# First block of a two-layer graph network kernel: loads reordered, GpSimd without arithmetic there, two buffers of normalized rows, moments in four batches, bias added per block

## Chip, cores and metric

The kernel runs on one core of one Trainium2 chip. The metric is the device time of one execution in microseconds (us), lower is better. The engines are named TensorE (PE), VectorE (DVE), ScalarE (ACT), GpSimd (POOL) and SyncE (SP, which here only queues DMA loads and stores).

## What is computed

There are 4096 nodes with 128 features each, a dense 4096 x 4096 matrix `adj` (mostly zeros, treated as dense), and two layers, all in float32:

```python
h  = maximum(layernorm(x), 0)                       # rows of 128
def branch(v, W, b, eps):                           # v is h or x2
    ax = adj @ v
    t = ax + (1 + eps) * ax                         # (2 + eps) * ax
    for i in range(3): t = relu(t @ W[i].T + b[i])
    return t
x0 = x + concat(branch(h, W1, b1, eps1), branch(x2, W2, b2, eps2)) @ Wm.T + bm

h2   = maximum(layernorm(x0), 0)
node = h2 @ N1                                      # 16 coefficients a row
y    = sum over k of node[:, k] * (h2 @ N2[k])      # 16 products of 128 x 128
out  = x0 + relu(adj @ y + node @ b)
```

## The kernel before

**Exact products.** float32 products are made of three faster ones: each operand is split into `hi` (rounded by a copy to the type float32r) and `lo` (the value less `hi`), and `hi*hi + hi*lo + lo*hi` is accumulated (L797, L798, L799, the function `exact`). ScalarE makes the `hi` parts (activation with Copy), another engine the `lo` parts by a subtraction.

**Tiling.** The result rows are taken in 8 blocks of 512. For a block, `adj` comes in 16 chunks of 128 x 1024 (512 KB), each covering two tiles of 128 source rows. A chunk goes through a ring of 8 raw slots and a ring of 4 split slots: `adj_hi_part` (ScalarE, L419), `adj_lo_part` (VectorE, L585), then 6 products of 128x512 for `h` and 6 for `x2`. In the first pass (8 blocks) `adj` is multiplied with `h` and `x2`; in the second pass with `y`. Each block's later work (three layers, merge, normalization, transposes, 16 pair products a tile, `node_work`) is laid over the chunks of the next block at fixed chunk numbers (`FIRST_PASS`, `SECOND_PASS`, `LAG`); `plan` turns lists of (chunk, step) into the order of each engine. There is no dynamic order: each engine runs its list, and waits on semaphores.

**The first block** (block 0 of the first pass) has extra work. While its 16 chunks are multiplied, the `h_hi`, `h_lo`, `x2_hi` and `x2_lo` of all 32 tiles are made, in 8 groups of four tiles (512 columns); products of chunk c need group c // 2. For `h`:

- VectorE takes the statistics of x (`x_halves`, L591), then the moments of a batch of groups (`x_moments`, `row_moments`) with seven small instructions, ScalarE takes the square root (`root`, L430), and VectorE the reciprocal, one Newton step and the shift (`x_scale`, `row_scale`). Before, the batches are groups 0-1, 2-3 and 4-7.
- Groups 1 to 4 are normalized by ScalarE (`normalize_x`, L490), groups 0, 5, 6 and 7 by VectorE (L632, through `normalize`). All go through one buffer `normed`, so a group waits until `h_lo` of the group before has been made.
- ScalarE makes `h_hi` (L496), VectorE `h_lo` (L711).

For `x2`, ScalarE makes `x2_hi` (L479) from a slot of `x2_raw` (four slots, lying in the tile `prod`), and GpSimd makes `x2_lo` (L339). In the trace's names `x_hi` and `x_lo` stand for these. GpSimd also adds the bias `bm` to x (in place, into `y`, L334: `add_bm`), one group of four tiles at a time, from x2 group 5 on, and makes `pair_lo` (L359) from the weights `pair_w`, which are loaded into `prod` once all x2 groups are done. `add_residual` (L648) later adds the merged result to that sum, block by block.

**Loads.** SP's queue has, in this order: x groups 0 and 1, chunk 0, x2 group 0, chunks 1 and 2, x2 group 1, x groups 2 and 3, chunks 3 and 4, x2 group 2, chunk 5, x2 group 3, x groups 4 to 7, and then chunks 6 to 15 with x2 groups 4 to 7 between them. x and x2 lie row by row in memory, so each row of 512 bytes is a piece of its own. The small weights are issued from GpSimd's queue behind its first subtraction.

**TensorE in the first block** runs the x2 products of chunks 0 and 1, then their h products, and from chunk 2 on x2 then h of each chunk; the last chunk has h first. Block 1 starts with the h products of its first chunk, behind `act_hi` of block 0's h branch (`take_acc`: ScalarE copies the sum out of the accumulator twice, L433 and L435, behind three `adj_hi` of block 1).

## Time and profile before

| | |
|---|---|
| median of three runs | 741.25 us (740.78 to 742.12) |
| the profiled execution: its own time | 741.12 us |
| its span, first to last instruction | 739.4 us |
| mean granted TensorE clock | 0.991 |
| TensorE busy | 697.1 us (94%) |
| VectorE busy | 544.5 us (74%) |
| ScalarE busy | 378.8 us (51%) |
| GpSimd busy | 256.5 us (35%) |
| DMA | 150.81 MB, mean 204 GB/s |

Times in the trace are counted from the span's start. A row of a timeline gives the start, the time that the instruction (or the run of `xN` merged ones) took, the engine, the line, the operation, the tiles written and read, and in brackets how long the engine had been idle before and what released it. The granted clock is a share of TensorE's full 2.4 GHz. Busy time of an engine does not say that it bounds the kernel; idle time of TensorE, and who ends it, says more.

### The profile page before, as it was taken

How to read it: one execution, taken by the hardware profiler on the slowest of the kernel's cores; microseconds unless marked ns; L12 is line 12 of the kernel's file. 1: busy time of each engine (PE TensorE's matmuls, PEld its weight loads, DVE VectorE, ACT ScalarE, POOL GpSimd, SP SyncE). 2: the span in 40 equal slices, each digit the busy share in tenths (PEclk: the TensorE clock that was granted, in tenths of full speed). 3: DMA queues.
4: the chain of work that ended last, by engine and by line, in shares of the span. 5: the costliest groups of instructions: out<-in, count | busy, mean ns of one | idle time of the engine just before them, and what ended most of it. 6: DMA issues, size and time to landing. Idle time of an engine off the chain costs nothing.

```text
span 739.4 us, 10583 instructions
## 1 busy us (share of the span) xinstructions
PE 697.1 (94%) x3090; PEld 563.0 (76%) x3090; DVE 544.5 (74%) x718; ACT 378.8 (51%) x485; POOL 256.5 (35%) x214
## 2 busy tenths in 40 slices
PE   3987999999999999999999999999799899999997
PEld 2766888788778878877887887788578668888885
DVE  6899565965666586566658657565988889999996
ACT  4756642543363254336325433642575367877774
POOL 3266007503900750390085049008636910000000
PEclk9999999999999999999999999999999999999999
DMA  8929552445154244515514451583589699999960
GB/s 289 351 79 338 170 171 87 144 150 188 48 182 169 83 153 154 175 57 184 169 72 165 146 171 58 192 288 115 177 289 379 216 303 408 400 383 391 381 252 29
DMA packets 53507, 150.81 MB, mean 204 GB/s; under 512 B 5088, under 2 KB 17408, under 8 KB 53360
## 3 DMA queue, kind: packets, MB, share of 16 engines
q1 hardware_dynamic: 51984, 145.77, 56.6%
q0 software_dynamic: 1504, 4.81, 1.7%
q8 instruction: 8, 0.13, 0.1%
q14 instruction: 11, 0.09, 0.0%
HBM read 144.27 MB, written 6.29 MB: 204 GB/s over the span
## 4 chain that ended last, share of the span: by engine, by line
PE 75%; DVE 13%; issue 4%; ACT 3%; POOL 3%; DMA 1%; DVEq 0%; POOLq 0%; SPq 0%; ACTq 0%
PE bank L797 23%; PE bank L799 22%; PE bank L798 22%; DVE adj_lo L585 7%; DVE normed L632 2%; PE bank L853 2%; POOL psums L382 2%; PE bank L842 2%; ACT adj_hi L419 1%; PE bank L839 1%; PE bank L840 1%; PE bank L867 1%; DVE act_lo L641 1%; DMA adj_raw<-adj_t 1%; POOL psums L378 1%
## 5 line engine op out<-in xcount | busy, mean ns | idle before, releaser
L585 DVE TENSOR_TENSOR adj_lo<-adj_raw,adj_hi 128x1024 fp32r<-128x1024 f32 x208 | 284.3, 1391 | 60.7 <-ACT adj_hi L419 55.5
L419 ACT ACTIVATE adj_hi<-adj_raw 128x1024 fp32r<-128x1024 f32 x160 | 168.9, 1061 | 175.1 <-PE bank L799 168.3
L797 PE MATMUL bank<-adj_hi,h_hi 128*128 128x512 f32 x512 | 206.4, 403 | 10.7 <-DVE adj_lo L585 6.4
L799 PE MATMUL bank<-adj_hi,h_lo 128*128 128x512 f32 x512 | 201.6, 394 | 0.0
L798 PE MATMUL bank<-adj_lo,h_hi 128*128 128x512 f32 x512 | 200.6, 392 | 0.0
L672 DVE TENSOR_TENSOR prod<-bank,node 128x512 f32<-128x512 f32 x128 | 85.2, 689 | 63.9 <-PE bank L799 60.1
L797 PEld LDWEIGHTS bank<-adj_hi,h_hi 128*128 128x128 f32 x512 | 97.0, 190 | 37.1 <-DVE h_lo L754 5.6
L797 PE MATMUL bank<-adj_hi,x_hi 128*128 128x512 f32 x256 | 103.6, 405 | 19.7 <-POOL x_lo L339 12.3
L799 PEld LDWEIGHTS bank<-adj_hi,h_lo 128*128 128x128 f32 x512 | 96.8, 189 | 21.8
L798 PEld LDWEIGHTS bank<-adj_lo,h_hi 128*128 128x128 f32 x512 | 97.2, 190 | 19.6
L382 POOL TENSOR_TENSOR psums<-psums,prod 128x512 f32<-128x512 f32 x64 | 103.6, 1619 | 5.5
L799 PE MATMUL bank<-adj_hi,x_lo 128*128 128x512 f32 x256 | 102.8, 402 | 0.0
L798 PE MATMUL bank<-adj_lo,x_hi 128*128 128x512 f32 x256 | 102.8, 401 | 0.0
L369 POOL DMA_DIRECT2D x_kept<-x_new x8 | 4.5, 558 | 256.6 <-ACT node L465 256.6
L797 PEld LDWEIGHTS bank<-adj_hi,x_hi 128*128 128x128 f32 x256 | 48.9, 191 | 32.6 <-issue 12.3
L585 DVE TENSOR_TENSOR adj_lo<-more_raw,adj_hi 128x1024 fp32r<-128x1024 f32 x48 | 58.8, 1226 | 6.3
L425 ACT ACTIVATE adj_hi<-more_raw 128x1024 fp32r<-128x1024 f32 x48 | 51.2, 1067 | 14.1 <-PE bank L799 14.1
L799 PEld LDWEIGHTS bank<-adj_hi,x_lo 128*128 128x128 f32 x256 | 48.8, 191 | 12.2
L798 PEld LDWEIGHTS bank<-adj_lo,x_hi 128*128 128x128 f32 x256 | 49.1, 192 | 10.9
L425 ACT ACTIVATE adj_hi<-adj_raw 128x1024 fp32r<-128x1024 f32 x48 | 50.0, 1060 | 12.7 <-PE bank L799 12.7
L378 POOL TENSOR_TENSOR psums<-prod 128x512 f32<-128x512 f32 x32 | 44.0, 1375 | 24.2 <-DVE prod L672 22.1
L433 ACT ACTIVATE act_f<-bank,small 128x512 f32<-128x512 f32 x48 | 33.0, 691 | 37.3 <-PE bank L842 37.3
(90 smaller groups left out, 705.0 us busy)
## 6 DMA issues: line engine op xcount, KB each, us to landing
adj_raw<-adj_t SPq DMA_DIRECT2D x208, 512.0 KB, 4.2
more_raw<-adj_t SPq DMA_DIRECT2D x48, 512.0 KB, 6.3
y<-x SPq DMA_DIRECT2D x8, 256.0 KB, 8.1
prod<-x SPq DMA_DIRECT2D x8, 256.0 KB, 9.4
x_kept<-x_new POOLq DMA_DIRECT2D x8, 256.0 KB, 2.5
node_b_kept<-node_b_new POOLq DMA_DIRECT2D x8, 256.0 KB, 3.0
x<-x_kept SPq DMA_DIRECT2D x8, 256.0 KB, 4.1
node_b<-node_b_kept SPq DMA_DIRECT2D x8, 256.0 KB, 4.6
```

What stands on the lines that cost most here:

```text
L378: nc.gpsimd.tensor_tensor(psums[:], prod[:, 0], prod[:, 1], ALU.add).then_inc(sum_step, 1)
L382: nc.gpsimd.tensor_tensor(psums[:], psums[:], prod[:, q], ALU.add).then_inc(sum_step, 1)
L419: nc.scalar.activation(adj_hi[:, c % RING, :], adj_raw[:, c % RAW_RING, :], ACT.Copy).then_inc(hi_ready, 1)
L425: nc.scalar.activation(adj_hi[:, c % RING, :], long_ring(c), ACT.Copy).then_inc(hi_ready, 1)
L433: nc.scalar.activation(act_f32[:, br, :], source, func, **affine).then_inc(act_f32_ready[br], 1)
L585: nc.vector.tensor_tensor(adj_lo[:, c % RING, :], adj_raw[:, c % RAW_RING, :] if raw is None else raw, adj_hi[:, c % RING, :].bitcast(F32) ...
L632: done = nc.vector.tensor_scalar(normed[:, j, :], rows[:, tiles.start + j, :], mean[:, col], rstd[:, col], ALU.subtract, ALU.mult)
L672: nc.vector.tensor_tensor(prod[:, q], pair_acc[q][:].rearrange("p (k f) -> p k f", k=QK), coef, ALU.mult).then_inc(prod_done, 1)
L797: nc.tensor.matmul(acc, hi, right_hi, start=start, stop=False)
L798: nc.tensor.matmul(acc, hi, right_lo, start=False, stop=False)
L799: return nc.tensor.matmul(acc, lo, right_hi, start=False, stop=stop)
L842: nc.tensor.matmul(mlp_acc[br][:], square_hi[:, w], act_lo[:, br, :], start=False, stop=True).then_inc(mlp_done[br], 1)
```

## The change

- The host lays x and x2 out by partition, so that a load of a group has one piece of 2 KB (x2) or 4 KB (x, two groups at once) for each partition.
- SP's queue is put in a new order; `square_w` and `merge_w` are issued there ahead of chunk 8, and `pair_w` comes in four quarters into the x2 slots as they become free.
- GpSimd has no arithmetic in the first block. `x2_lo` and `pair_lo` are made by VectorE.
- All eight groups are normalized by ScalarE, in two buffers in turn (`normed` and `x0_new`).
- Moments and scales are taken in four batches of two groups.
- The bias is added per block by VectorE, one chunk ahead of `add_residual`, in all eight blocks.
- TensorE's first two chunks take the products with `adj_hi` ahead of those with `adj_lo`.
- The `pair_hi` copies are made at chunk 15 of the first block.

```diff
-    BATCHES = (range(0, 2), range(2, 4), range(4, BLOCKS))
+    BATCHES = tuple(range(g, g + 2) for g in range(0, BLOCKS, 2))
...
+        normed_x = [normed, x0_new]
...
+            def load_x(n):
+                sp.dma_start(y[:, batch_tiles(n), :], x[:, batch_tiles(n), :]).then_inc(x_in[n], 16)
...
+            def load_pair(n):
+
+                sp.wait_ge(x2_lo_ready, BLOCKS - QUARTERS + n + 1)
+                sp.dma_start(x2_raw[:, n, :], pair_w[:, n * BLOCK:(n + 1) * BLOCK]).then_inc(pair_in[n], 16)
 
             load_x(0)
+            load_x2(0)
+            load_chunk(0, 0)
+            load_chunk(0, 1)
+            load_x2(1)
             load_x(1)
...
             load_chunk(0, 2)
+            load_chunk(0, 3)
+            load_x2(2)
+            load_chunk(0, 4)
             load_x(2)
...
             load_chunk(0, 5)
             load_x2(3)
...
+            load_x(3)
+            load_chunk(0, 6)
+            load_chunk(0, 7)
+            sp.dma_start(square_raw, square_w).then_inc(square_in, 16)
+            sp.dma_start(wm, merge_w).then_inc(merge_in, 16)
+            for c in range(RAW_RING, CHUNKS):
+                if c % 2 == 0:
+                    load_x2(c // 2)
+                slot_free(0, c)
                 load_chunk(0, c)
...
+            for n in range(QUARTERS):
+                load_pair(n)
...
-            def add_bm(g):
-
-                pool.wait_ge(normed_ready, g + 1)
...
-            for g in range(BLOCKS):
-                pool.wait_ge(x2_hi_ready, g + 1)
-                slot = x2_raw[:, g % QUARTERS, :].rearrange("p (t d) -> p t d", t=TILES)
-                nc.gpsimd.tensor_tensor(x2_lo[:, tiles_of(g), :], slot, x2_hi[:, tiles_of(g), :].bitcast(F32),
-                                        ALU.subtract).then_inc(x2_lo_ready, 1)
...
+            pool.dma_start(small[:], small_w).then_inc(small_in, 16)
+            pool.dma_start(basis[:], basis_w).then_inc(basis_in, 16)
...
             def normalize_x(g):
 
                 sc.wait_ge(shift_ready, BATCH_OF[g] + 1)
-
-                sc.wait_ge(h_lo_ready, g)
+                if g >= 2:
+
+                    sc.wait_ge(h_lo_ready, g - 1)
...
+            work = plan([(0, lambda: root(0, batch_tiles(0))), (1, lambda: x2_hi_part(1)), (1, lambda: h_hi_part(0)),
+                         (2, lambda: h_hi_part(1)), (3, lambda: root(1, batch_tiles(1))), (3, lambda: x2_hi_part(2)),
+                         (4, lambda: h_hi_part(2)), (5, lambda: x2_hi_part(3)), (5, lambda: h_hi_part(3)),
+                         (6, lambda: root(2, batch_tiles(2))), (7, lambda: x2_hi_part(4)), (7, lambda: h_hi_part(4)),
+                         (9, lambda: x2_hi_part(5)), (9, lambda: h_hi_part(5)), (10, lambda: root(3, batch_tiles(3))),
+                         (11, lambda: x2_hi_part(6)), (11, lambda: h_hi_part(6)),
+                         (13, lambda: x2_hi_part(7)), (13, lambda: h_hi_part(7)), (14, square_hi_part),
+                         (15, aux_weights)] + [(15, lambda n=n: pair_hi_part(n)) for n in range(QUARTERS)])
+            x2_hi_part(0)
...
+                ve.wait_ge(bm_added, b + 1)
...
+            def add_bm(b):
+                t = bass.ds(b * TILES, TILES)
+                bm = rows[:, 0:D].rearrange("p (o d) -> p o d", o=1).to_broadcast([P, TILES, D])
+                nc.vector.tensor_tensor(y[:, t, :], y[:, t, :], bm, ALU.add).then_inc(bm_added, 1)
...
+                            + [(LAG + at["merge"] - 1, lambda: add_bm(b)),
+                               (LAG + at["merge"], lambda: add_residual(b)),
...
-            work = plan([(0, lambda: x_scale(0)), (0, lambda: normalize_x(0)),
...
-                         (9, eps_plus_2), (12, lambda: normalize_x(7)), (10, lambda: normalize_x(6)), (8, lambda: normalize_x(5)), (11, lambda: h_lo_part(6)),
-                         (12, square_lo_part), (13, lambda: h_lo_part(7))])
+            work = plan([(1, lambda: x2_lo_part(1)), (1, lambda: h_lo_part(0)), (1, lambda: x_halves(2)),
+                         (2, lambda: x_halves(3)), (2, lambda: x_moments(1)), (2, lambda: h_lo_part(1)),
+                         (3, lambda: x_scale(1)), (3, lambda: x2_lo_part(2)), (4, lambda: x_halves(4)),
+                         (4, lambda: h_lo_part(2)), (5, lambda: x2_lo_part(3)), (5, lambda: x_halves(5)),
+                         (5, lambda: x_moments(2)), (5, lambda: h_lo_part(3)), (6, lambda: x_scale(2)),
+                         (7, lambda: x2_lo_part(4)), (7, lambda: x_halves(6)), (8, lambda: h_lo_part(4)),
+                         (9, lambda: x_halves(7)), (9, lambda: x2_lo_part(5)), (9, lambda: x_moments(3)),
+                         (10, lambda: h_lo_part(5)), (10, lambda: x_scale(3)), (11, lambda: x2_lo_part(6)),
+                         (12, lambda: h_lo_part(6)), (13, lambda: x2_lo_part(7)), (14, lambda: h_lo_part(7)),
+                         (14, square_lo_part), (15, eps_plus_2)]
+                        + [(15, lambda n=n: pair_lo_part(n)) for n in range(QUARTERS)])
             x_halves(0)
             x_halves(1)
+            x2_lo_part(0)
             x_moments(0)
+            x_scale(0)
             for c in range(CHUNKS):
                 adj_lo_part(0, c, held=c >= RING)
                 for step in work.get(c, []):
                     step()
-            ve.wait_ge(bm_added, BLOCKS)
+            ve.wait_ge(normed_ready, BLOCKS)
+            ve.wait_ge(pair_lo_ready, QUARTERS)
...
+            def first_chunk_x2(c):
+
+                tiles = [(k, slice(n * BLOCK, (n + 1) * BLOCK)) for n, k in enumerate(range(2 * c, 2 * c + 2))]
+                pe.wait_ge(hi_ready, c + 1)
+                pe.wait_ge(x2_hi_ready, 1)
+                for k, cols in tiles:
+                    nc.tensor.matmul(acc_x2[:], x2_hi[:, k, :], adj_hi[:, c, cols], start=(k == 0), stop=False)
+                pe.wait_ge(x2_lo_ready, 1)
...
+                pe.wait_ge(lo_ready, c + 1)
...
+            first_chunk_x2(0)
+            first_chunk_x2(1)
             first_block_h(0)
             first_block_h(1)
```

## Rows read from the trace of the kernel before

**Rows 1.** the profile page, busy time by engine: us (share of the span) xinstructions

```profile
PE 697.1 (94%) x3090; PEld 563.0 (76%) x3090; DVE 544.5 (74%) x718; ACT 378.8 (51%) x485; POOL 256.5 (35%) x214
```

**Rows 2.** busy time by stretch; five engines, clock, DMA share, GB/s

```profile
12.30:16.50 4.20, 4.20 (x10) 3.01 (x11) 4.13 (x10) 2.66 (x5) 3.15 (x6) 1.00 1.08 374
12.30:70.70 58.40, 50.96 (x194) 39.60 (x194) 54.73 (x95) 36.30 (x59) 33.54 (x25) 0.94 0.77 270
44.00:47.50 3.50, 3.49 (x9) 2.72 (x10) 3.50 (x5) 1.90 (x3) 2.47 (x2) 0.52 0.00 0
60.70:64.50 3.80, 3.80 (x10) 3.00 (x11) 3.80 (x3) 2.72 (x5) 3.51 (x2) 0.57 1.03 419
```

**Rows 3.** timeline of TensorE: start, us, line, tiles, idle before and its releaser

```profile
12.30 0.77 PE L797 MATMUL bank<-adj_hi,x_hi 128*128 128x512 f32 x1 [12.30 <-POOL x_lo L339]
...
44.01 0.70 PE L797 MATMUL bank<-adj_hi,x_hi 128*128 128x512 f32 x1 [3.38 <-DVE adj_lo L585]
...
54.00 0.40 PE L797 MATMUL bank<-adj_hi,x_hi 128*128 128x512 f32 x1
54.23 0.40 PE L798 MATMUL bank<-adj_lo,x_hi 128*128 128x512 f32 x1
...
60.70 0.50 PE L797 MATMUL bank<-adj_hi,x_hi 128*128 128x512 f32 x1 [3.75 <-DVE adj_lo L585]
...
70.78 0.50 PE L797 MATMUL bank<-adj_hi,h_hi 128*128 128x512 f32 x1
```

**Rows 4.** timeline of VectorE and GpSimd, from 38.9 and from 58.3 us

```profile
38.90 3.92 DVE L632 TENSOR_SCALAR normed<-y,stat 128x128 f32<-128x128 f32 x4
42.74 1.21 DVE L585 TENSOR_TENSOR adj_lo<-adj_raw,adj_hi 128x1024 fp32r<-128x1024 f32 x1
...
39.98 2.50 POOL L334 TENSOR_TENSOR y<-y,rows 128x512 f32<-128x512 f32 x2
...
58.36 2.28 DVE L585 TENSOR_TENSOR adj_lo<-adj_raw,adj_hi 128x1024 fp32r<-128x1024 f32 x1
```

**Rows 5.** groups by line, 0 to 60 us; busy us and mean ns

```profile
L419 ACT ACTIVATE adj_hi<-adj_raw 128x1024 fp32r<-128x1024 f32 x16 | 16.7, 1045 | 6.8 <-DMA adj_raw<-adj_t 6.8
...
L591 DVE BATCH_NORM_STATS2 halves<-y 128x6 f32<-128x128 f32 x32 | 6.8, 279 | 3.5 <-DMA y<-x 3.5
L490 ACT ACTIVATE normed<-y,stat 128x128 f32<-128x128 f32 x16 | 6.6, 484 | 2.1 <-DVE stat L700 2.1
...
L479 ACT ACTIVATE x_hi<-prod 128x512 fp32r<-128x512 f32 x8 | 4.9, 617 | 0.0
L711 DVE SCALAR_TENSOR_TENSOR h_lo<-normed,h_hi 128x512 fp32r<-128x512 f32 x7 | 4.8, 688 | 2.8 <-ACT h_hi L496 2.8
```

**Rows 6.** DMA at the start; last two columns: DMA share, GB/s

```profile
2.00:4.00 2.00, 0.00 (x0) 0.00 (x0) 0.12 (x1) 0.36 (x2) 0.00 (x0) 1.00 0.93 260
4.00:7.00 3.00, 0.00 (x0) 0.00 (x0) 2.21 (x13) 0.00 (x0) 0.00 (x0) 1.00 0.76 191
7.00:10.00 3.00, 0.00 (x0) 0.00 (x0) 0.53 (x3) 1.28 (x3) 0.00 (x0) 1.00 1.04 395
```

**Rows 7.** timeline of ScalarE and VectorE: first chunk, row scales, a subtraction

```profile
8.72 1.06 ACT L419 ACTIVATE adj_hi<-adj_raw 128x1024 fp32r<-128x1024 f32 x1 [6.35 <-DMA adj_raw<-adj_t]
...
34.70 0.24 DVE L619 RECIPROCAL stat<-stat 128x16 f32<-128x16 f32 x1
...
35.70 1.22 DVE L585 TENSOR_TENSOR adj_lo<-adj_raw,adj_hi 128x1024 fp32r<-128x1024 f32 x1
...
74.26 1.29 DVE L641 TENSOR_TENSOR act_lo<-act_f,act_hi 128x512 fp32r<-128x512 f32 x2
```

**Rows 8.** timeline around the residual sum, third block and last

```profile
158.39 0.69 DVE L648 TENSOR_TENSOR x_new<-bank,y 128x512 f32<-128x512 f32 x1 [2.46 <-PE bank L853]
...
545.79 0.68 DVE L648 TENSOR_TENSOR x_new<-bank,y 128x512 f32<-128x512 f32 x1
...
552.73 0.66 PE L860 MATMUL bank<-ident,normed 128*128 128x128 f32 x4 [1.44 <-DVE normed L632]
```

118 lines of the change are left out of this document (33 added, 85 removed).

## The prediction

> **What bounds the kernel now.** I read the page first: TensorE is busy 94% of the span [rows 1], so the rest of the kernel is paid in matrix products and only what is idle, or slow, on TensorE can be won. Of the 42.3 us in which it is not busy, 12.3 lie before its first product [rows 3] and 7.4 (58.40 less 50.96) in the stretch from there to 70.7 [rows 2]: nearly half in a tenth of the span. So I cut that part into stretches and read the timeline of TensorE in it. The reader is to see four things.
>
> - Nothing is multiplied before 12.30 us, when the first x2_lo of GpSimd is there [rows 3].
> - The first ten products fill 4.20 us [rows 2]; later ones follow each other every 0.23 us (54.00 and 54.23) [rows 3]. The same slow pace comes back behind each long gap: the granted clock is 0.52 from 44.0 and 0.57 from 60.7 [rows 2], that is mostly the 1.2 GHz level, and ten products there need 3.80 us where 2.3 would do: 1.5 us too much.
> - TensorE waits 3.38 us before 44.01 and 3.75 us before 60.70, both for VectorE's adj_lo [rows 3].
> - Block 1 begins at 70.78 [rows 3]. The 192 products of block 0 at 0.232 us are 44.5 us, so from 12.30 they could be done at 56.8. The block loses 13.9 us: some 7.4 in the two gaps (a little more than the idle time shown, as the next product was due before the last one ended), 4.8 to the slow pace (4.20 less 2.3, 3.50 less 2.1, 3.80 less 2.3 [rows 2]), the rest in small waits.
>
> Why VectorE is late there: the four normalizations of 128x128 take 3.92 us while GpSimd runs its two additions of bm [rows 4]; four such bare instructions cannot be that long by size (a group of four statistics of the same size takes 0.86 us on it: 6.8 us over 8 [rows 5]). adj_lo too takes 2.28 us beside GpSimd and 1.21 us without [rows 4]. In 58.4 us VectorE is busy 54.73 and GpSimd 33.54 [rows 2]: the two stretch each other, and ScalarE waits for `normed` in turn.
>
> **The change, part by part.** From 70.78 on the program of TensorE is the same; so the gain is how much earlier block 1 can begin, less what the moved bm costs later.
>
> 1. *Loads.* Before, chunk 0 could be taken at 8.72 us [rows 7], behind two x loads. The rate was 260 GB/s, then 191, then 395 [rows 6]: some 3 us go by before the queues run fully. Now x(0) (0.52 MB), x2(0) (0.26) and chunk 0 (0.52) come first, in rows of 4 and 2 KB. With a start at 2.0 us, 0.6 MB moved by 5.0 and near 390 GB/s from 6.5, and, assumed, 0.6 us from the last byte until an engine can go: x(0) at 5.3, x2(0) at 6.2, chunk 0 at 7.7, chunk 1 at 9.1, x(1) at 10.9, chunk 2 at 12.2. Bounds: as before in the same bytes (chunk 0 at 8.7), or no slow start at all (6.4); I take the middle. Behind that every load is over 1 us ahead of its use.
> At this place a rule bears. The first 2 us, nearly all in 512-byte packets, ran at 260 GB/s [rows 6], against 395 later. The Trainium skill (DMA: Bandwidth & Descriptors, Specifications) puts the least transfer for line rate at 512 B; by that the longer rows give nothing and the start would be some 0.7 us later (0.52 MB at 260 against 395 GB/s), the time then 729.3. The mix of sizes and a cold start are not separable in those rows.
>
> 2. *Unit costs without GpSimd.* VectorE: adj_lo 1.22, of which the next instruction overlaps 0.08 (3.92 after 38.90 is 42.82, and adj_lo starts at 42.74 [rows 4]); a group of statistics 0.8 [rows 5]; a 512-column subtraction 0.65 (1.29 for two [rows 7]); h_lo 0.69 [rows 5]; row scales with shift 1.0 (34.70 to 35.70 [rows 7]); the moments, a like run of small instructions, 1.0 too. ScalarE: adj_hi 1.04, the 512-column copy 0.62, a normalization of four tiles 1.65 (6.6 over 4) [rows 5]. x2_lo and pair_lo have no row on VectorE; the bounds are act_lo's 0.65 and h_lo's 0.69 on the same shape.
> VectorE up to adj_lo(15): 16 x 1.22, 8 x 0.85, 4 x 2.0, 8 x 0.69, 8 x 0.65, square_lo 0.9, that is 46 us, 43 with the overlap. ScalarE: 16 x 1.04, 8 x (0.62 + 1.65 + 0.62), roots, square, small weights, that is 42 us. TensorE: 44.5 + 1.9 for the slow first products + 0.5 for the basis, 46.9 us. No engine can hide another by much; the order decides, so it has to be walked.
>
> 3. *The walk.* VectorE: x_halves 5.3 to 6.9, x2_lo(0) 7.5, moments 8.5. ScalarE: adj_hi(0) 7.7 to 8.75, root 8.85. TensorE begins at 8.8 with the four products that need no adj_lo. VectorE: scales to 9.9, adj_lo(0) to 11.1, adj_lo(1) 12.2. ScalarE: adj_hi(1) 10.1, normalize(0) from 10.6 to 12.25, h_hi(0) 12.9, so h_lo(0) is there at 13.6 and h(0) begins about 14.3; h(1) ends at 17.5. Then adj_lo(3) 19.1, adj_lo(6) 28.75 against TensorE free at 28.6, adj_lo(9) 36.0, scales(3) 41.1, adj_lo(12) 45.7 against 45.9, adj_lo(14) 50.4, adj_lo(15) 53.0 against 54.2. TensorE, at 2.78 us a chunk, ends block 0 at 57.0: all waits after 18 us add up to a few tenths, so no gap is long enough to bring the slow pace back.
> What is late next is ScalarE: from scales(3) at 41.1 it has its work without a break (two groups, five adj_hi, square, aux weights, four pair_hi, three adj_hi of block 1, then act_hi of the h branch), and this ends at 57.5. Block 1 begins at 57.5 instead of 70.78: 13.2 us won. The four pair_hi and pair_lo are moved in ahead of adj_hi and adj_lo of block 1; pair_lo ends near 56 and adj_lo(16) near 57, just covered. If that cover is gone, up to 1.3 us show.
>
> 4. *SP's queue.* Square_w and merge_w are now before chunk 8 (0.5 MB, 1.3 us), and SP waits for x2_lo(g-4) ahead of x2 and for adj_lo(c-8); both are five or more chunks ahead. The last pair load waits for x2_lo(7) at 48.0, and block 1's chunks queue behind it; they are wanted at 53.4. Hidden, cover some 2 us. The three small loads of GpSimd start at 1.7 us and are wanted after 30.
>
> 5. *bm per block.* Eight additions of 128x512 at 0.65 to 0.69 us. In seven blocks VectorE stands idle 2.46 us right after it, before x_new [rows 8]: hidden; without that idle time they would cost 4.8 us together. In the last block x_new begins at 545.79 without any wait and TensorE then waits 1.44 us for `normed` [rows 8]: there the addition is on the path, 0.65 us, once. The bounds are 0 and 0.65; I take 0.65.
>
> 6. *Two buffers for normalized rows, four batches, the early products with x2_hi*: they cost one more set of moments and scales (2 us of VectorE, in the sum above) and what they give is in the walk.
>
> Sum: 13.2 - 0.65 = 12.5 us. The profiled execution took 741.1 us with a span of 739.4, the median of the three runs is 741.25, so there is no difference to carry: 741.1 - 12.5 = 728.6 us.
>
> **The rivals.**
> - *ScalarE and VectorE wait for each other in turn* (chance 0.14). Each group goes VectorE, ScalarE, VectorE, and both queues are fixed; the walk leaves only tenths between adj_lo and TensorE. If each of the last six groups slips by the unhidden length of a normalization less its slack, about 1 us, the gain is 6 us less: 734.6. For it: VectorE has 43 us of work in 48 us. Against it: the walk already has these waits in it. The skill (Perfetto Trace Analysis, Optimizing Scalar/DVE Operations) says that moving work between GpSimd and VectorE might not help, as they share a read port; that is this outcome in its mild form.
> - *The loads and waits give all that they can* (0.12): the DMA starts at its full rate and TensorE is never held: chunk 0 at 6.4, first product at 7.5, and 7.5 + 46.9 = 54.4; with act_hi behind it block 1 begins at 55: 726.
> - *The long instructions were not GpSimd's doing* (0.04). Then VectorE's two-input work, 31 us of the 46, stays at 2.28 / 1.22 and adds 27 us; block 1 begins near 83 (adj_lo(15) at 80, one chunk more): 12 us later than now, about 754. It is slower than now once adj_lo(15) comes after 67.3 us, 14 us later than walked, that is once VectorE's sum passes 57 us. Against it: 3.92 and 1.21 us stand side by side in the same stretch, and only GpSimd's work differs. The skill (SBUF — State Buffer, Who interferes with whom) has a VectorE instruction with two SBUF inputs contend with a GpSimd one that reads SBUF; the trace agrees, 2.28 against 1.21 us.
> - *The stall only moves*, because act_hi or block 1's chunks come much later than walked and the slow pace returns there (0.05): 3.5 + 1.5 us back, on top of slips: 736 to 739.
>
> **How the numbers follow.** The forecast has 0.65. From 726.0 (the second rival) to 733.0 (two thirds of the first): this leaves out the deep part of the first rival and the last two. About 0.2% (1.5 us) is what a measurement can tell here; every case but the third is over it: faster 0.95, same 0.01, slower 0.04.
>
> **What would show it.** The first product at 8 to 9.5 us; no 128x128 or 128x1024 instruction of VectorE beyond 1.25 us in block 0; no wait of TensorE over 1.5 us between 15 and 57 us and a granted clock near 1 there; block 1 at 55 to 61 us; the third block's x_new still with idle time before it; from block 1 on the same lengths as now. It is wrong if TensorE shows a gap above 3 us again, if VectorE's busy time in block 0 is over 50 us, or if a block after the first becomes longer.

## The result and the profile after

The changed kernel takes 733.07 us (median of four runs, 732.75 to 734.9), the kernel before 741.05 in the same runs (740.78 to 742.12): a ratio of 0.9895, 95% interval 0.9876 to 0.9914, so faster by about 1%. The forecast was 728.6, with a range of 726.0 to 733.0. The direction was right; 8.0 us are won where 12.5 were forecast, and the time lies just above the range.

The page of the changed kernel (in its lines, `adj_hi` is L396, `adj_lo` L557, `add_residual` L621, `add_bm` L630, `exact` L786 to L788):

```profile
span 731.5 us, 10619 instructions
...
PE 696.6 (95%) x3090; PEld 561.5 (77%) x3090; DVE 540.2 (74%) x734; ACT 385.4 (53%) x502; POOL 222.7 (30%) x192
```

Busy time by stretch, columns as in [rows 2], which this answers:

```profile
8.90:12.30 3.40, 3.11 (x7) 2.02 (x8) 2.96 (x7) 2.17 (x5) 0.00 (x0) 1.00 1.03 416
12.30:58.50 46.20, 45.66 (x189) 35.82 (x187) 40.40 (x98) 40.66 (x73) 0.00 (x0) 1.00 0.77 295
540.80:548.20 7.40, 6.78 (x28) 5.29 (x29) 7.00 (x14) 4.83 (x6) 0.00 (x0) 0.77 0.99 392
```

TensorE is busy 45.66 us of the 46.20 that remain of block 0, GpSimd does nothing there, and the clock is fully granted: both gaps of [rows 3] and the slow pace behind them are gone. The third row is new: near the end of the kernel the clock is 0.77.

The timeline of TensorE shows where:

```profile
8.90 1.22 PE L884 MATMUL bank<-adj_hi,x_hi 128*128 128x512 f32 x2 [8.90 <-ACT adj_hi L396]
...
11.27 1.22 PE L890 MATMUL bank<-adj_lo,x_hi 128*128 128x512 f32 x2 [0.29 <-DVE adj_lo L557]
...
29.95 0.50 PE L786 MATMUL bank<-adj_hi,x_hi 128*128 128x512 f32 x1 [0.54 <-DVE adj_lo L557]
...
59.63 0.50 PE L786 MATMUL bank<-adj_hi,h_hi 128*128 128x512 f32 x1 [0.98 <-ACT act_hi L412]
...
540.84 0.47 PE L786 MATMUL bank<-adj_hi,h_hi 128*128 128x512 f32 x1 [1.99 <-DVE adj_lo L557]
...
543.89 1.06 PE L849 MATMUL bank<-ident,normed 128*128 128x128 f32 x4 [0.59 <-DVE normed L604]
```

Block 1 begins at 59.63 instead of 70.78 [rows 3], 11.15 us earlier; 13.2 were forecast. I call this distance to the kernel before at one and the same product the *lead*. It is 11.15 us at the start of block 1, 10.56 where the second pass begins (522.61 before), 8.43 where the opening of that pass ends and 7.90 at the end of the span. In this opening the products are already those of the second pass, and the later work of the first pass's last block (layers, merge, normalization) is laid over them; "the last block" below means this stretch. So 2.1 us are missing at block 1, and 3.2 more are lost later, where the forecast had 0.65.

The start, on ScalarE and then on VectorE (compare [rows 7]):

```profile
7.79 1.06 ACT L396 ACTIVATE adj_hi<-adj_raw 128x1024 fp32r<-128x1024 f32 x1 [0.91 <-DMA adj_raw<-adj_t]
...
10.26 1.06 ACT L396 ACTIVATE adj_hi<-adj_raw 128x1024 fp32r<-128x1024 f32 x1 [1.23 <-DMA adj_raw<-adj_t]
...
5.63 1.64 DVE L563 BATCH_NORM_STATS2 halves<-y 128x6 f32<-128x128 f32 x8 [4.52 <-DMA y<-x]
...
28.68 1.22 DVE L557 TENSOR_TENSOR adj_lo<-adj_raw,adj_hi 128x1024 fp32r<-128x1024 f32 x1
```

x group 0 is there at 5.63 (walked 5.3), chunk 0 is taken at 7.79 (7.7), but chunk 1 at 10.26 instead of 9.1. From there the walked chain runs about 1 us late: adj_lo(6), the row at 28.68, ends at 29.90 instead of 28.75, and TensorE waits 0.54 us for it. The chain hangs on chunk 1 rigidly: in this kernel and the ten made from it below that leave GpSimd without arithmetic in block 0 (all but e6), ScalarE takes chunk 1 between 9.76 and 10.53 us, and block 0's last product begins 47.96 to 48.00 us after that in every one.

ScalarE at the turn to block 1, and SP's issues (start, time over all merged issues, line):

```profile
51.87 2.18 ACT L479 ACTIVATE pair_hi<-prod 128x512 fp32r<-128x512 f32 x4
54.81 1.06 ACT L396 ACTIVATE adj_hi<-adj_raw 128x1024 fp32r<-128x1024 f32 x1 [0.76 <-DMA adj_raw<-adj_t]
56.07 1.06 ACT L396 ACTIVATE adj_hi<-adj_raw 128x1024 fp32r<-128x1024 f32 x1 [0.21 <-DMA adj_raw<-adj_t]
57.37 1.06 ACT L396 ACTIVATE adj_hi<-adj_raw 128x1024 fp32r<-128x1024 f32 x1 [0.23 <-DMA adj_raw<-adj_t]
58.33 0.67 ACT L410 ACTIVATE act_f<-bank,rows 128x512 f32<-128x512 f32 x1
58.90 0.68 ACT L412 ACTIVATE act_hi<-bank,rows 128x512 fp32r<-128x512 f32 x1
...
38.51 10.83 SPq L238 DMA_DIRECT2D prod<-pair_w  x3
49.72 16.06 SPq L218 DMA_DIRECT2D adj_raw<-adj_t  x13
```

SP stands in front of the last load of `pair_w` until x2_lo(7) exists, and only then, at 49.72, issues the first chunk of block 1. ScalarE waits 0.76 + 0.21 + 0.23 us for three chunks, and act_hi, on which block 1 hangs, stands behind them.

VectorE around the residual sum, in the third block (which answers to the first of [rows 8]):

```profile
142.60 0.69 DVE L630 TENSOR_TENSOR y<-y,rows 128x512 f32 x1
...
147.29 0.69 DVE L621 TENSOR_TENSOR x_new<-bank,y 128x512 f32<-128x512 f32 x1 [2.41 <-PE bank L842]
```

and VectorE, then GpSimd, in the last one:

```profile
532.97 1.23 DVE L557 TENSOR_TENSOR adj_lo<-adj_raw,adj_hi 128x1024 fp32r<-128x1024 f32 x1 [1.21 <-ACT adj_hi L396]
534.11 0.68 DVE L630 TENSOR_TENSOR y<-y,rows 128x512 f32<-128x512 f32 x1
534.71 2.32 DVE L557 TENSOR_TENSOR adj_lo<-adj_raw,adj_hi 128x1024 fp32r<-128x1024 f32 x1
536.95 0.68 DVE L621 TENSOR_TENSOR x_new<-bank,y 128x512 f32<-128x512 f32 x1
...
534.47 1.47 POOL L378 TENSOR_TENSOR h_lo<-y,h_hi 128x512 fp32r<-128x512 f32 x1 [1.56 <-ACT h_hi L521]
```

The addition itself is 0.68 us in both. In the third block 2.41 us of idle time remain behind it, so it is hidden. In the last block it moves the next adj_lo to 534.71, behind the start of a subtraction of GpSimd (it makes `y_lo` for the second pass, which lies in `h_lo`), and that adj_lo takes 2.32 us instead of 1.22. What counts is which of the two starts first, as the same two overlap without the addition too (e1 below). TensorE then waits 1.99 us at 540.84, and its four transposes at 543.89 take 1.06 us instead of 0.66 [rows 8]: of the 2.1 us lost here 1.7 are gone when that wait ends, and the other 0.4 go in the slow stretch behind it.

### The profile page after: what moved, and what is told of

Same layout as the page of the kernel before. It is cut to its first block, busy times and chain, and to the rows that moved or that the text cites. A ratio compares the mean times of both kernels' runs of the same rounds, so it can differ in the third digit from the quotient of the medians.

```text
span 731.5 us, 10619 instructions
## 1 busy us (share of the span) xinstructions
PE 696.6 (95%) x3090; PEld 561.5 (77%) x3090; DVE 540.2 (74%) x734; ACT 385.4 (53%) x502; POOL 222.7 (30%) x192
## 4 chain that ended last, share of the span: by engine, by line
PE 75%; DVE 11%; ACT 4%; issue 4%; POOL 3%; DMA 2%; SPq 0%; DVEq 0%; POOLq 0%; ACTq 0%
PE bank L786 23%; PE bank L788 22%; PE bank L787 22%; DVE adj_lo L557 6%; DMA adj_raw<-adj_t 2%; PE bank L842 2%; POOL psums L359 2%; ACT adj_hi L396 2%; PE bank L831 2%; PE bank L828 1%; PE bank L829 1%; PE bank L856 1%; DVE act_lo L613 1%; ACT normed L468 1%; POOL psums L355 1%
## 5 line engine op out<-in xcount | busy, mean ns | idle before, releaser
L557 DVE TENSOR_TENSOR adj_lo<-adj_raw,adj_hi 128x1024 fp32r<-128x1024 f32 x208 | 282.0, 1376 | 56.7 <-ACT adj_hi L396 52.1
L396 ACT ACTIVATE adj_hi<-adj_raw 128x1024 fp32r<-128x1024 f32 x160 | 168.8, 1061 | 169.2 <-PE bank L788 165.9
L786 PE MATMUL bank<-adj_hi,h_hi 128*128 128x512 f32 x512 | 206.7, 404 | 14.2 <-DVE adj_lo L557 9.0
L788 PE MATMUL bank<-adj_hi,h_lo 128*128 128x512 f32 x512 | 201.5, 394 | 0.0
L786 PEld LDWEIGHTS bank<-adj_hi,h_hi 128*128 128x128 f32 x512 | 96.7, 189 | 41.1 <-issue 7.1
L788 PEld LDWEIGHTS bank<-adj_hi,h_lo 128*128 128x128 f32 x512 | 96.7, 189 | 22.2
L786 PE MATMUL bank<-adj_hi,x_hi 128*128 128x512 f32 x252 | 100.1, 397 | 0.5 <-DVE adj_lo L557 0.5
L787 PE MATMUL bank<-adj_lo,x_hi 128*128 128x512 f32 x252 | 99.7, 395 | 0.0
L788 PE MATMUL bank<-adj_hi,x_lo 128*128 128x512 f32 x252 | 99.5, 395 | 0.0
L557 DVE TENSOR_TENSOR adj_lo<-more_raw,adj_hi 128x1024 fp32r<-128x1024 f32 x48 | 58.8, 1226 | 6.3
L402 ACT ACTIVATE adj_hi<-adj_raw 128x1024 fp32r<-128x1024 f32 x48 | 50.1, 1060 | 13.2 <-PE bank L788 13.2
L786 PEld LDWEIGHTS bank<-adj_hi,x_hi 128*128 128x128 f32 x252 | 47.4, 188 | 12.0 <-DVE adj_lo L557 1.0
L788 PEld LDWEIGHTS bank<-adj_hi,x_lo 128*128 128x128 f32 x252 | 47.1, 187 | 11.8
L787 PEld LDWEIGHTS bank<-adj_lo,x_hi 128*128 128x128 f32 x252 | 47.3, 188 | 10.8
L355 POOL TENSOR_TENSOR psums<-prod 128x512 f32<-128x512 f32 x32 | 44.0, 1373 | 24.7 <-DVE prod L650 22.6
```

The costliest lines, as they stand in the source:

```text
L355: nc.gpsimd.tensor_tensor(psums[:], prod[:, 0], prod[:, 1], ALU.add).then_inc(sum_step, 1)
L396: nc.scalar.activation(adj_hi[:, c % RING, :], adj_raw[:, c % RAW_RING, :], ACT.Copy).then_inc(hi_ready, 1)
L402: nc.scalar.activation(adj_hi[:, c % RING, :], long_ring(c), ACT.Copy).then_inc(hi_ready, 1)
L557: nc.vector.tensor_tensor(adj_lo[:, c % RING, :], adj_raw[:, c % RAW_RING, :] if raw is None else raw, adj_hi[:, c % RING, :].bitcast(F32) ...
L786: nc.tensor.matmul(acc, hi, right_hi, start=start, stop=False)
L787: nc.tensor.matmul(acc, hi, right_lo, start=False, stop=False)
```

## The experiments

"Start" is the start of block 1. The lead is given at the start of block 1 / start of the last block / its end / end of the span; it is taken from one profiled execution of each kernel. Each ratio is to the kernel before as it ran beside that kernel; its median there was 741.05 us for the changed kernel, 740.55 for e1 to e4, 740.49 for e5 to e8, 740.52 for e9 to e12 and 740.31 for e13 and e14. So medians of different groups are compared by their distance to the kernel before.

| kernel | start | lead | median us | ratio, 95% |
|---|---|---|---|---|
| before | 70.78 | 0 | 741.05 | 1 |
| changed | 59.63 | 11.15 / 10.56 / 8.43 / 7.90 | 733.07 | 0.9895 [0.9876, 0.9914] |
| e1 no bm | 59.30 | 11.49 / 10.91 / 10.88 / 10.72 | 730.42 | 0.9865 [0.9848, 0.9881] |
| e2 bm two chunks ahead | 59.33 | 11.45 / 11.0 / 9.45 / 8.93 | 732.32 | 0.9889 [0.9873, 0.9906] |
| e12 bm a block ahead | 59.84 | 10.94 / 10.55 / 10.53 / 10.02 | 730.85 | 0.9873 [0.9851, 0.9896] |
| e3 chunks first | 58.64 | 12.14 / 11.53 / 9.49 / 8.93 | 731.48 | 0.9878 [0.9861, 0.9894] |
| e4 = e2 + e3 | 58.65 | 12.14 / 11.70 / 10.15 / 9.64 | 731.53 | 0.9877 [0.9861, 0.9894] |
| e5 before + bm per block | 60.64 | 10.15 / 10.26 / 8.56 / 8.42 | 732.78 | 0.9890 [0.9874, 0.9907] |
| e11 before + ScalarE normalizes | 64.84 | 5.94 / 6.12 / 6.10 / 5.89 | 735.02 | 0.9926 [0.9903, 0.9950] |
| e6 x2_lo on GpSimd | 62.42 | 8.36 / 8.26 / 4.18 / 4.02 | 734.45 | 0.9911 [0.9895, 0.9928] |
| e7 rows of 512 bytes | 58.90 | 11.88 / 11.40 / 7.44 / 6.95 | 733.40 | 0.9895 [0.9877, 0.9913] |
| e8 one buffer | 59.46 | 11.32 / 10.76 / 6.99 / 6.50 | 733.43 | 0.9894 [0.9869, 0.9918] |
| e9 = e3 + e12 | 58.38 | 12.41 / 11.89 / 11.87 / 11.36 | 729.72 | 0.9859 [0.9836, 0.9881] |
| e10 = e5 + bm a block ahead | 60.87 | 9.91 / 10.01 / 9.99 / 9.85 | 731.60 | 0.9885 [0.9862, 0.9908] |
| e13 = e9 + 20 memsets | 58.87 | 11.92 / 11.41 / 11.38 / 10.88 | 729.82 | 0.9854 [0.9838, 0.9871] |
| e14 = e9 + 10 memsets | 58.44 | 12.34 / 11.76 / 11.73 / 11.20 | 730.00 | 0.9864 [0.9846, 0.9882] |

### What the moved bias costs in the last block

The changed kernel without the addition of `bm`, so that the bias is missing from its result:

```diff
-                ve.wait_ge(bm_added, b + 1)
...
-                            + [(LAG + at["merge"] - 1, lambda: add_bm(b)),
-                               (LAG + at["merge"], lambda: add_residual(b)),
+                            + [(LAG + at["merge"], lambda: add_residual(b)),
```

> The changed kernel without the eight additions of bm and without the wait for them (the bias is left out of the result). Theory A (the addition on VectorE costs in three ways: 0.6 us by itself in the last block, 1.1 us because the adj_lo behind it then falls beside GpSimd's subtraction and is stretched, and 0.07 to 0.11 us in every block of the loop): the lead of 10.56 us over the kernel before stays through the last block, the stall of 1.99 us ahead of 540.84 is gone, the span is 728.8 to 729.2, block 1 still begins at 59.6. Rival B (the last block is slower because its loads and GpSimd's work sit differently, not because of bm): span 731 to 731.5.

VectorE, then GpSimd, in the last block of this kernel:

```profile
533.75 1.22 DVE L557 TENSOR_TENSOR adj_lo<-adj_raw,adj_hi 128x1024 fp32r<-128x1024 f32 x1
...
534.12 2.02 POOL L378 TENSOR_TENSOR h_lo<-y,h_hi 128x512 fp32r<-128x512 f32 x1 [1.56 <-ACT h_hi L521]
```

The last block costs 0.03 us (10.91 to 10.88) instead of 2.13. The median is 10.1 us under the kernel before, where that of the changed kernel is 8.0 under it. So the addition in the last block is the cause of its loss. The rows show how: adj_lo and the subtraction overlap here as well, but adj_lo starts 0.37 us ahead and keeps its 1.22 us, while the subtraction takes 2.02 us instead of the 1.47 of the changed kernel. With the addition adj_lo starts 0.24 us behind and ends 1.08 us after the subtraction. The 0.6 us lost over the seven blocks before stay: they are not bm's.

The addition one chunk earlier:

```diff
-                            + [(LAG + at["merge"] - 1, lambda: add_bm(b)),
+                            + [(LAG + at["merge"] - 2, lambda: add_bm(b)),
```

> The changed kernel with the addition of bm one chunk earlier (merge - 2 instead of merge - 1) in every block. Theory A: in the last block it falls into the 1.21 us in which VectorE waits for ScalarE's adj_hi ahead of 532.97, so the residual sum, the adj_lo behind it and TensorE are as in the kernel before: span 729.4 to 729.6; the 0.07 to 0.11 us per block stay. Rival B: the stretched adj_lo comes with the order of ScalarE and GpSimd and stays: at most 0.6 us won, span 730.9 or more.

GpSimd, then VectorE, in the last block of this kernel:

```profile
530.46 2.01 POOL L378 TENSOR_TENSOR h_lo<-y,h_hi 128x512 fp32r<-128x512 f32 x1 [2.62 <-ACT h_hi L521]
...
531.23 1.79 DVE L630 TENSOR_TENSOR y<-y,rows 128x512 f32<-128x512 f32 x1
532.94 3.46 DVE L557 TENSOR_TENSOR adj_lo<-adj_raw,adj_hi 128x1024 fp32r<-128x1024 f32 x2
```

Now the addition itself starts behind a subtraction of GpSimd (530.46 to 532.47) and takes 1.79 us instead of 0.68. It delays the adj_lo behind it, so that the second of them again starts just behind the next subtraction: the two take 3.46 us instead of 2.36. TensorE still waits 1.81 us at 540.22; the block costs 1.55 instead of 2.13. That the addition would be free one chunk earlier was wrong: moved by a chunk it only meets another instruction of GpSimd.

Out of the last block altogether, each block adding the bias for the next:

```diff
-                            + [(LAG + at["merge"] - 1, lambda: add_bm(b)),
+                            + ([(LAG + at["merge"] - 1, lambda: add_bm(b + 1))] if ahead else [])
...
+            add_bm(0)
```

(`ahead` is false in the last block; `add_bm(0)` stands ahead of VectorE's loop over the blocks.)

> The changed kernel with the bias added one block ahead, nothing else: what the last block costs the change. Theory A: block 1 at 59.3 to 59.6 as now, last block without the loss of 2.2 us, span 728.9 to 729.3. Rival: 731 or more.

The last block costs 0.02 us with the bias still added, and the median is 9.7 us under the kernel before, 1.7 more than that of the changed kernel. The start is that of the changed kernel, within the scatter of the start (below).

### What holds block 1 back

Block 1's first three chunks ahead of the last two quarters of `pair_w`:

```diff
-            for n in range(QUARTERS):
+            for n in range(2):
                 load_pair(n)
...
+            for c in range(3):
+                slot_free(1, c)
+                load_chunk(1, c)
+            for n in range(2, QUARTERS):
+                load_pair(n)
...
```

> The changed kernel with the first three chunks of block 1 queued on SP behind the second quarter of the pair weights, ahead of the third and fourth. Theory C (block 1 begins at 59.63 instead of 58.5 because ScalarE waits 0.76, 0.21 and 0.23 us for these chunks, whose loads stand behind the wait for the last x2_lo): the three waits are gone, act_hi comes 1.1 us earlier, block 1 begins at 58.5, span 730.4. Rival D (ScalarE's own chain sets act_hi and the last pair quarter now comes late instead): block 1 at 59.2 or later, span 731 to 731.5.

ScalarE, then TensorE:

```profile
53.96 0.63 ACT L487 ACTIVATE pair_hi<-prod 128x512 fp32r<-128x512 f32 x1 [0.46 <-DMA prod<-pair_w]
54.50 2.94 ACT L404 ACTIVATE adj_hi<-adj_raw 128x1024 fp32r<-128x1024 f32 x3
...
57.91 0.68 ACT L420 ACTIVATE act_hi<-bank,rows 128x512 fp32r<-128x512 f32 x1
...
58.64 0.50 PE L794 MATMUL bank<-adj_hi,h_hi 128*128 128x512 f32 x1
```

The three adj_hi run as one block with no wait, 2.94 us instead of 3.62 (54.81 to 58.43), and act_hi starts at 57.91 instead of 58.90. Block 1 begins 0.99 us earlier; the last pair_hi now waits 0.46 us for its load, which is cheaper. The queue was the cause. The two edits, this one and the earlier addition, together:

> Both of the two edits before this one. If A and C hold and don't touch each other: 731.5 - 2.0 - 1.1 = 728.4, block 1 at 58.5, no stall of TensorE over 1 us in the last block of the first pass. If they share a cause, less than the sum of the two gains.

Start 58.65 as in e3, last block 1.55 as in e2, with its wait of 1.81 us, so what e2 got wrong is wrong here too. The span falls by 1.7 us to 729.8, where the two edits alone give 1.0 each. The medians of e3 and e4 are equal (731.48 and 731.53).

### Which part of the change gives the gain

The kernel before with one part of the change alone, bm taken off GpSimd and added per block by VectorE:

```diff
-                if g == 5:
-                    pool.wait_ge(rows_in, 16)
-                if g >= 5:
-                    add_bm(2 * g - 10)
-                    add_bm(2 * g - 9)
-            add_bm(BLOCKS - 2)
-            add_bm(BLOCKS - 1)
...
+                            + [(LAG + at["merge"] - 1, lambda: add_bm(b)),
```

> The kernel before with one part of the change: the bias is added per block by VectorE, one chunk ahead of the residual sum; GpSimd keeps its subtractions x2_lo and pair_lo but has no additions in the first block. Theory A (the two gaps of 3.4 and 3.8 us came from VectorE's normalizations standing behind GpSimd's additions, 3.9 us for four that need 1.1 alone): the gap before chunk 9 falls to 1 us or less, that before chunk 13 likewise, the slow pace behind them is gone, block 1 begins at 62 to 63.5; then 0.6 and 2.2 us are lost later, span 733.5 to 735. Rival E (any GpSimd arithmetic is enough, x2_lo alone keeps the gaps): block 1 at 67 or later, span 738 or more.

VectorE, GpSimd and TensorE:

```profile
42.62 2.08 DVE L619 TENSOR_SCALAR normed<-y,stat 128x128 f32<-128x128 f32 x4
...
42.62 1.31 DVE L619 TENSOR_SCALAR normed<-y,stat 128x128 f32<-128x128 f32 x1
...
41.97 1.88 POOL L333 TENSOR_TENSOR x_lo<-prod,x_hi 128x512 fp32r<-128x512 f32 x1 [3.06 <-ACT x_hi L466]
...
40.94 0.51 PE L791 MATMUL bank<-adj_hi,x_hi 128*128 128x512 f32 x1 [1.45 <-DVE adj_lo L572]
...
60.64 0.50 PE L791 MATMUL bank<-adj_hi,h_hi 128*128 128x512 f32 x1
```

The four normalizations, on VectorE as before, take 2.08 us instead of 3.92 [rows 4] beside one subtraction of GpSimd. The first of them takes 1.31 us (the third row is this one alone) and ends 0.08 us after that subtraction, whose end is at 43.85; the other three, with GpSimd at rest, take 0.85 together. In the kernel before, each of the first three took 1.2 to 1.3 us and ended 0.08 us after one instruction of GpSimd. So they are not slower there, they wait for GpSimd's instruction to end, once each. The largest wait of TensorE is 1.45 us, the slow pace does not return, and block 1 begins 10.15 us earlier than before, more than expected; of this some 1.1 us come from an earlier first product (11.18 against 12.30), as the first chunks happened to come earlier in this execution.

The median, 732.78, is that of the whole change: the ratios are 0.9890 and 0.9895. This is the main finding: one part of eight was worth what all eight were. The other parts together win another 1.0 us at block 1 (11.15 against 10.15; 1.6 if both are counted from the taking of chunk 1, at 9.67 in e5 and 10.26 in the changed kernel). They lose it again: 0.7 us in the drift from block to block, 0.4 in the last block and 0.4 in the second pass.

The kernel before with groups 5 to 7 normalized by ScalarE, GpSimd unchanged:

```diff
-                         (8, lambda: x2_hi_part(5)), (9, lambda: h_hi_part(5)),
-                         (10, lambda: x2_hi_part(6)), (11, lambda: h_hi_part(6)),
+                         (8, lambda: x2_hi_part(5)), (9, lambda: normalize_x(5)), (9, lambda: h_hi_part(5)),
+                         (10, lambda: x2_hi_part(6)), (11, lambda: normalize_x(6)), (11, lambda: h_hi_part(6)),
...
-                         (12, square_hi_part), (13, lambda: h_hi_part(7)), (14, aux_weights)])
+                         (12, square_hi_part), (13, lambda: normalize_x(7)), (13, lambda: h_hi_part(7)), (14, aux_weights)])
...
-                         (9, eps_plus_2), (12, lambda: normalize_x(7)), (10, lambda: normalize_x(6)), (8, lambda: normalize_x(5)), (11, lambda: h_lo_part(6)),
+                         (9, eps_plus_2), (11, lambda: h_lo_part(6)),
```

> The kernel before with one part of the change: groups 5, 6 and 7 are normalized by ScalarE instead of VectorE; GpSimd keeps its additions of bm. Theory A (GpSimd's additions stretch whatever of VectorE stands beside them): the additions now meet adj_lo, which takes 2.3 instead of 1.2 us; the two gaps shrink to about 1 us each, block 1 at 62 to 65. Rival K (only the four short normalizations are hurt, by waiting once each): block 1 at 60 to 61.

```profile
48.57 2.32 DVE L585 TENSOR_TENSOR adj_lo<-adj_raw,adj_hi 128x1024 fp32r<-128x1024 f32 x1
50.81 2.05 DVE L722 TENSOR_TENSOR square_lo<-act_f,square_hi 128x768 fp32r<-128x768 f32 x1
...
45.81 3.99 POOL L334 TENSOR_TENSOR y<-y,rows 128x512 f32<-128x512 f32 x2
```

With the normalizations gone from VectorE, GpSimd's instructions, now one behind the other, hold up adj_lo (2.32), square_lo (2.05) and h_lo (1.79) instead. Block 1 begins at 64.84: this gives 5.9 us where moving bm gave 10.2. Taking the work off VectorE helps too, but the larger part hangs on the work of GpSimd. The Trainium skill (SBUF — State Buffer, Who interferes with whom) has a VectorE instruction with two SBUF inputs contend with a GpSimd one that reads SBUF; 2.32 against 1.22 us agrees.

The changed kernel with x2_lo back on GpSimd:

```diff
+            for g in range(BLOCKS):
+                pool.wait_ge(x2_hi_ready, g + 1)
...
+                nc.gpsimd.tensor_tensor(x2_lo[:, tiles_of(g), :], slot, x2_hi[:, tiles_of(g), :].bitcast(F32),
+                                        ALU.subtract).then_inc(x2_lo_ready, 1)
...
             def x2_lo_part(g):
-                ve.wait_ge(x2_hi_ready, g + 1)
...
+                pass
```

> The changed kernel with the eight x2_lo back on GpSimd, nothing else. Theory A: a VectorE instruction of two inputs beside one of GpSimd is stretched by up to 1.1 us (adj_lo 1.22 to 2.3), more than the 0.6 us that VectorE saves per group, and the first x2_lo takes 1.7 instead of 0.7 us: block 1 at 60.5 to 62, span 732.5 to 734. Rival F (VectorE's load bounds block 0, so 5 us less on it help): block 1 at 58.5 to 59.5, span 731.5 or less. The later blocks should show whether the 0.07 to 0.11 us per block come back to zero when GpSimd has its longer program.

Block 1 begins at 62.42, 2.8 us later, although VectorE has 5.4 us less to do. In block 0 seven of its instructions start while GpSimd subtracts and are longer than in the changed kernel, by 6.2 us together: two adj_lo (2.32 instead of 1.22), and five of the small ones of 0.17 us, of which four take 0.94 to 1.27. What makes up the rest of the 2.8 us was not traced. The Trainium skill (Perfetto Trace Analysis, Optimizing Scalar/DVE Operations) says that moving work between GpSimd and VectorE might not help, as they share a read port. Here it helped in the direction towards VectorE: eight subtractions of 0.68 us taken over there cost less than the waiting that went with GpSimd's.

The changed kernel with x and x2 row by row in memory:

```diff
-                sp.dma_start(y[:, batch_tiles(n), :], x[:, batch_tiles(n), :]).then_inc(x_in[n], 16)
+                sp.dma_start(y[:, batch_tiles(n), :], x_tiles[:, batch_tiles(n), :]).then_inc(x_in[n], 16)
```

(`x_tiles` and `x2_tiles` are views in pieces of 512 bytes.)

> The changed kernel with x and x2 row by row in memory as before, so that their loads have pieces of 512 bytes; order and sizes of the loads as changed. Theory G (the longer pieces speed the start: 260 against 395 GB/s): ScalarE takes chunk 0 at 8.5 instead of 7.79 us and chunk 1 at 10.9 or later instead of 10.26, block 1 begins 0.7 us or more later, span 732.2 or more. Rival H (512-byte pieces are at line rate already): chunks 0 and 1 as now, span 731.5.

```profile
8.11 1.06 ACT L398 ACTIVATE adj_hi<-adj_raw 128x1024 fp32r<-128x1024 f32 x1 [2.03 <-DMA adj_raw<-adj_t]
...
9.76 1.06 ACT L398 ACTIVATE adj_hi<-adj_raw 128x1024 fp32r<-128x1024 f32 x1 [0.49 <-DMA adj_raw<-adj_t]
```

Chunk 0 is taken 0.32 us later and chunk 1 0.50 us earlier than in the changed kernel; block 1 begins 0.73 us earlier. So the layout gives nothing that can be seen over the scatter of the start: chunk 0 is taken between 7.46 and 8.11 us in the kernels made from the changed one, at 8.72 in the kernel before, and at 7.59, 7.79 and 8.30 in e5, e10 and e11, whose loads stand in the same order as there. By that the new order of the loads gives nothing that shows at chunks 0 and 1 either. The Trainium skill (DMA: Bandwidth & Descriptors, Specifications) puts the least transfer for line rate at 512 B. This run agrees: from 2 to 4 us its loads ran at 291 GB/s, those of the changed kernel at 208, so the 260 GB/s of [rows 6] was no matter of size.

The changed kernel with one buffer of normalized rows:

```diff
-        normed_x = [normed, x0_new]
+        normed_x = [normed, normed]
...
+                sc.wait_ge(h_lo_ready, g)
```

> The changed kernel with one buffer of normalized rows: a group waits for h_lo of the group before it. Theory I (ScalarE would have to wait for VectorE's queue): the second group of each pair starts after h_lo, which VectorE reaches 1 to 2 us later; four pairs give 4 to 6 us on ScalarE, of which TensorE sees most: block 1 at 62 to 64, span 734 to 736. Rival J (ScalarE has slack in block 0): block 1 at 60 or earlier.

Block 1 begins at 59.46 against 59.63, with chunk 1 taken at 9.97 against 10.26. Counted from there adj_lo(15) ends 0.6 us later than in the changed kernel, but block 0's last product does not begin later (47.97 against 47.99 us), and block 1 begins 0.1 us later: the second buffer gives next to nothing.

### Both repairs, and the small edit repaired

> The changed kernel with two edits: the first three chunks of block 1 are queued ahead of the last two quarters of the pair weights, and the bias of block b + 1 is added in block b (that of block 0 ahead of the loop), so that the last block of the first pass has no addition. Theory A: both losses are gone and they are independent: block 1 at 58.5 to 58.7, the last block keeps its lead, span 739.4 - 12.1 + 0.6 (drift of the blocks) + 0.2 = 728.0 to 728.4, time 729.7 to 730.1. Rival: as with the earlier addition, another instruction falls beside GpSimd's and the last block keeps 1.5 us of loss: span 729.7.

VectorE in the last block:

```profile
531.63 2.36 DVE L565 TENSOR_TENSOR adj_lo<-adj_raw,adj_hi 128x1024 fp32r<-128x1024 f32 x2 [1.21 <-ACT adj_hi L404]
533.91 0.68 DVE L629 TENSOR_TENSOR x_new<-bank,y 128x512 f32<-128x512 f32 x1
```

The two adj_lo run back to back in 2.36 us, x_new follows at once, and the last block keeps the whole lead. The median is 729.72 us (729.62 to 730.01), the best of all: 10.8 us under the kernel before, where the changed kernel was 8.0 under it.

> The kernel before with one edit: the bias is added by VectorE, one block ahead of its use, and no longer by GpSimd in the first block. Nothing of the loads, buffers, batches or x2_lo is changed. Theory A: block 1 at 60.6 as in the run with the addition per block, and its loss of 1.7 us in the last block is gone: span 729.0 to 729.5, so this small edit alone beats the whole change. Rival: the last block is late for another reason: span 731.

731.60 us (731.2 to 732.04), with the last block at 0.02 us. The kernel before with nothing but bm moved, and moved well, is at least as fast as the whole change (8.9 us under the kernel before against 8.0, with overlapping intervals of the ratios; its span is 1.9 us shorter); the rest of the change, with its chunks in the right order, is then worth some 1.9 us (731.60 to 729.72).

### The drift from block to block

The lead of the changed kernel falls by 0.07 to 0.11 us in each of the seven blocks from block 1 on, 0.6 us together. It falls by 0.4 to 0.6 us in every kernel made from the changed one, with bm or without (e1), except in e6, by 0.10; and it does not fall in those made from the one before. The rows of TensorE show where: at the first product of a block, here of the fourth, in the kernel before and then in the changed one.

```profile
198.75 0.49 PE L797 MATMUL bank<-adj_hi,h_hi 128*128 128x512 f32 x1 [0.27 <-DVE adj_lo L585]
...
187.80 0.49 PE L786 MATMUL bank<-adj_hi,h_hi 128*128 128x512 f32 x1 [0.38 <-DVE adj_lo L557]
```

TensorE waits there for the block's first adj_lo. In both kernels that adj_lo has started just behind an instruction of GpSimd; it takes 2.18 and 2.29 us and ends 1.08 us after it. So it is the same contention, with GpSimd's instruction some 0.1 us later in the changed kernel. GpSimd has waited for VectorE's products before it, and this wait differs. Its group in the kernel before, in the changed one and in e6 (the last columns are the idle time before it and who ended it):

```profile
L378 POOL TENSOR_TENSOR psums<-prod 128x512 f32<-128x512 f32 x32 | 44.0, 1375 | 24.2 <-DVE prod L672 22.1 <-POOL y L386 0.2
```

```profile
L355 POOL TENSOR_TENSOR psums<-prod 128x512 f32<-128x512 f32 x32 | 44.0, 1373 | 24.7 <-DVE prod L650 22.6 <-POOL y L363 0.2
```

```profile
L361 POOL TENSOR_TENSOR psums<-prod 128x512 f32<-128x512 f32 x32 | 44.0, 1374 | 24.2 <-DVE prod L656 22.1 <-POOL y L369 0.2
```

The kernels with no drift or next to none (22.1 us) have arithmetic of GpSimd in block 0; those with it (22.6 or 22.7) have none. e6 shows that this is no chance: it differs from the changed kernel in the eight subtractions alone, and has 22.1 us. The theory was that it is the place of GpSimd's loop in its program, tested on e9 by instructions without use ahead of that loop:

```diff
+            for i in range(20):
+                nc.gpsimd.memset(spare[:, 6 + i:7 + i], 0.0)
```

> The best version so far with twenty one-column memsets of GpSimd ahead of its loop, about the number of instructions that the change took away there. They run long before the loop and delay nothing. Theory L (where GpSimd's loop lies in its program sets how soon it wakes after VectorE's product, and with it the 0.07 to 0.11 us that each block loses): GpSimd's wait for the products falls from 22.6 to 22.1 us, the drift over seven blocks from 0.57 to 0.1 us or turns, span 727.5 to 727.7. Rival M (the loss has to do with VectorE's or SP's program): no change, 728.1.

> The same with ten memsets. Theory L: either of the two levels (22.1 or 22.6 us of waiting), not one between them if it is a matter of where the loop's first instructions lie. Rival M: no change, 728.1.

Neither changes anything: the wait stays at 22.6 us, the drift at 0.51 and 0.58. The theory fell. That the drift goes with the missing work of GpSimd in block 0 is shown; why its later waits are longer without it is open.

## Why the prediction was wrong

The gain at block 1 and its mechanism were right, the sum was not. Of the span, 731.5 us were measured and 726.9 follow from the forecast (739.4 less 12.5). The missing 4.6 us are 1.5 (step 1) + 0.6 (step 4) + 1.5 (step 5) + 0.6 (drift) + 0.5 (second pass), with a rounding of 0.1:

- *Step 1, loads: missed for chunk 1.* Chunk 0 came as walked (7.79 against 7.7), chunk 1 at 10.26 against 9.1. The chain of VectorE and ScalarE has no slack to take that back: adj_lo(14) ends at 51.3 (walked 50.4), adj_lo(15) at 53.9 (53.0), and block 0 ends at 58.48 (57.0; its last product begins at 58.25 and is worth 0.23), 1.5 us late. Of this 1.2 us are chunk 1's, by the fixed 48 us from its taking to the last product, and the other 0.3 us the walk had too short. The walk had the first loads at a smooth rate and took 0.6 us from the last byte to the engine, which no row shows. And the profiled execution of the kernel before had a late start (chunk 1 at 10.86, against 9.67 to 10.45 in e5, e10 and e11 with the same order of loads), so what the loads seem to give between the two profiles (10.26 against 10.86) is scatter.
- *Step 2, unit costs: right.* adj_lo 1.22, x2_lo 0.67 within its bounds, four pair_lo 2.49, nothing of VectorE over 1.25 us in block 0, GpSimd without arithmetic. What the forecast calls stretching is, row by row, one engine's instruction waiting for the other's to end.
- *Step 3, the walk: right in its order and in what is late next* (act_hi on ScalarE), with no gap over 0.54 us after the start.
- *Step 4, SP's queue, "Hidden, cover some 2 us": failed.* The last pair load waited for x2_lo(7) as said, but the issue came at 49.72 against 48.0, and the first chunk could be taken only at 54.81, 5.1 us behind it and 0.76 later than ScalarE was free. Three chunks wait 1.20 us together, of which about 0.6 show at block 1 beyond the late end of block 0; e3 took them away and won 0.99. I had put no row to the time from an issue to an engine's start.
- *Step 5, bm: right for seven blocks, mis-sized in the last, 2.13 instead of 0.65.* I added the instruction's own length to the path and left out where it pushes its neighbour: from 0.37 us ahead of a GpSimd instruction to 0.24 behind its start, at 2.32 us instead of 1.22. TensorE's wait grew to 1.99 us, and behind it the clock fell. e1 and e12 show that all of it hangs on this addition. The very contention that the forecast named for block 0 was not looked for here.
- *"From 70.78 on the program of TensorE is the same": the program is, the time is not.* This term stood at nothing without a row for it. 0.6 us go in seven blocks, at the first adj_lo of each, and only where GpSimd has no arithmetic in block 0 (not bm, not the place of GpSimd's code; why is open). The forecast's own sign of being wrong, a block after the first that becomes longer, came here and in the last block.
- Another 0.5 us of lead goes in the second pass, 0.35 of it near 600 us; in e1, e5, e10 and e11 only 0.1 to 0.2. It wasn't traced further, and stays open.

The rivals: ScalarE and VectorE waiting for each other in turn did not come about (0.83 us of waits for adj_lo in block 0, not 6). The loads did not give all they can. "The long instructions were not GpSimd's doing" is refuted by e5, e6 and e11. "The stall only moves" held in a small form: block 1's chunks came late, and the slow pace returned, but in the last block. It was priced as one large mishap, and several small ones came together. The range reached to two thirds of one rival and gave no room to their sum. The median lies only 0.07 us above it, less than the runs scatter (732.75 to 734.9); that it nearly held is luck, as it was drawn for another cause, the slips of block 0, which did not come.
